# Layers 2 and 3 write one-hot selections to memory, layer 4 reads them instead of making them

### What does this kernel compute?

```python
h = relu(layernorm(x)); x = x + L0(h, edge_index)                       # layer 1: attention
h = relu(layernorm(x)); x = x + L1(h, src, dst)                         # layer 2: means and a GRU
#   a_in = segment_mean(feat_in[src], dst);  a_out = segment_mean(feat_out[dst], src)
h = relu(layernorm(x)); x = x + L2(h, edge_index, edge_type, node_type) # layer 3: means by relation
#   sums = segment_sum(x[src], dst * R + edge_type)
h = relu(layernorm(x)); x = x + L3(h, edge_attr, src, dst)              # layer 4: attention
#   e_att = h[src] @ Ws + edges @ We;   recv = h[dst] @ Wr
#   logits = mish(e_att + recv) @ attn_w
#   w = softmax of logits over the edges of one dst
#   out = segment_sum(w * e_att, dst)
```

### What does the change do?

Two arrays in memory take the selections, one block of 128x512 for each group. In `gather_sum`, SyncE stores `sel` (layer 2) or `selT` (layer 3) four steps after it has gone through the loads of that step, and VectorE writes a buffer of selections again only when its store has ended. In `att_edges`, VectorE's two instructions and the load of the row of node numbers are gone; SyncE loads `selT` in the row's place, and `sel` at a lag of 20 steps, once TensorE has made the sums of the buffer's last use.

```diff
+        self.t_sel = self.scratch("t_sel", (S // B, P, B * P))
+        self.t_selT = self.scratch("t_selT", (S // B, P, B * P))
...
+                def store(at):
+                    if at.k % B == 0:
+                        h = at.k // B
+                        hold(sp, q["selT"] if means else q["sel"], at.n + B)
+                        sp.dma_start((self.t_selT if means else self.t_sel)[bass.ds(at.n // B, 1), :, :]
+                                     .rearrange("o p w -> p (o w)"), (selT if means else sel)[:, h, :])\
+                            .then_inc(stored[h], 16)
+                self.steps(sp, [(0, numbers), (4, store)])
+                for h in range(G):
+                    sp.wait_ge(stored[h], 16 * s.steps // U)
...
                 def front(at):
                     self.refill(dve, at, idx, source, q["idx"], q["order"])
+                    if at.k % B == 0:
+                        hold(dve, stored[at.k // B], at.turn * 16)
                     self.select(dve, at, sel, q["summed"], q["sel"])
...
-            relrow = at.take([P, G, B * P])
...
                 def load(at, t):
-                    self.load_rows(sp, at, self.t_relrow, relrow, q["selT"], landed)
+                    if at.k % B == 0:
+                        h = at.k // B % G
+                        hold(sp, q["target"], at.n + B - U)
+                        sp.dma_start(selT[:, h, :], self.t_selT[bass.ds(at.n // B, 1), :, :].rearrange("o p w -> p (o w)"))\
+                            .then_inc(selT_in[h], 16)
                     r = at.k % U
                     hold(sp, q["projected"], at.n + 1 - U)
                     sp.dma_start(ea[:, r, :], io["edge_t"][bass.ds(t, 1), :, :]
                                  .rearrange("o p d -> p (o d)")).then_inc(loaded[r], 16)
-                self.steps(sp, [(0, load, self.til)], unit=N)
+                def load_sel(at):
+                    if at.k % B == 0:
+                        h = at.k // B % G
+                        hold(sp, q["summed"], at.n + B - U)
+                        sp.dma_start(sel[:, h, :], self.t_sel[bass.ds(at.n // B, 1), :, :].rearrange("o p w -> p (o w)"))\
+                            .then_inc(sel_in[h], 16)
+                self.steps(sp, [(0, load, self.til), (20, load_sel)], unit=N)
...
-                    hold(pe, q["selT"], at.n + 1)
+                    if k == 0:
+                        hold(pe, selT_in[h], at.uses(U) * 16 + 16)
...
-                        hold(pe, q["sel"], at.n + B)
+                        hold(pe, sel_in[at.k // B % G], at.uses(U) * 16 + 16)
...
-                    self.select_turned(dve, at, relrow, landed, selT, q["target"], q["selT"])
...
-                def select(at):
-                    self.select(dve, at, sel, q["summed"], q["sel"])
...
-                                 (18, row), (19, low), (24, select), (25, scale), (32, add, self.blk)], unit=N,
+                                 (18, row), (19, low), (25, scale), (32, add, self.blk)], unit=N,
```

More of the change, by code:

```diff
@@ L1115, in gather_sum @@
         zeroed = self.sem(f"{name}_zeroed")
+        stored = [self.sem(f"{name}_stored{h}") for h in range(G)]
         width = D + R_ if kinds else D
@@ L1158, in numbers @@
                     self.load_rows(sp, at, table, row, used, landed)
-                self.steps(sp, [(0, numbers)])
+                def store(at):
[8 more added lines that the diff above has]
+                    sp.wait_ge(stored[h], 16 * s.steps // U)
             @block.tensor
@@ L1682, in att_edges @@
         loaded = [self.sem(f"ae_loaded{r}") for r in range(U)]
-        landed = [self.sem(f"ae_landed{h}") for h in range(G)]
+        sel_in = [self.sem(f"ae_sel_in{h}") for h in range(G)]
+        selT_in = [self.sem(f"ae_selT_in{h}") for h in range(G)]
         with ExitStack() as c:
```

### What does the profiler show before the change?

The page is one execution under the profiler, slowest core; times in us unless marked ns, Lnnn a source line. Parts: engine busy times, 40 slices in busy tenths (PEclk is TensorE's granted clock), DMA queues, the critical chain, the costliest instruction groups (busy, mean ns, idle before and its releaser), DMA issues. The chain is left out here.

```text
span 7441.5 us, 139030 instructions
## 1 busy us (share of the span) xinstructions
PE 5058.4 (68%) x23150; PEld 4563.5 (61%) x23151; DVE 4213.6 (57%) x12924; ACT 1558.1 (21%) x3946; POOL 4765.1 (64%) x4270
## 2 busy tenths in 40 slices
PE   3999999937777765545555517787777856666665
PEld 2988888837777754444444414367777746666664
DVE  7555555565555541111111135666666669999998
ACT  3000000010000012222222204410000036556654
POOL 0776666427777768888888830057777737767664
PEclk9999999955555556656665659865555568888887
DMA  2433333325544446666666670243434435455553
GB/s 65 101 93 87 85 86 87 75 59 136 133 134 135 133 108 109 108 107 109 108 108 108 107 173 7 79 127 102 104 103 103 103 87 138 133 133 134 132 134 90
DMA packets 696730, 793.37 MB, mean 107 GB/s; under 512 B 105824, under 2 KB 464608, under 8 KB 696576
## 3 DMA queue, kind: packets, MB, share of 16 engines
q1 hardware_dynamic: 407344, 472.81, 22.2%
q0 software_dynamic: 235136, 287.46, 21.7%
q10 hardware_dynamic: 54096, 31.69, 1.6%
HBM read 664.67 MB, written 126.85 MB: 106 GB/s over the span
## 5 line engine op out<-in xcount | busy, mean ns | idle before, releaser
L1333 POOL DMA_INDIRECT t_out<-two_sums,aux x880 | 1368.4, 1555 | 301.9 <-issue 175.7
L688 POOL DMA_INDIRECT aux<-t_rel,aux x831 | 839.1, 1010 | 789.2 <-DVE aux L1195 536.2
L716 POOL DMA_INDIRECT two_sums<-t_sent,two_sums x880 | 907.5, 1031 | 465.2 <-issue 344.3
L688 POOL DMA_INDIRECT two_sums<-t_gat,two_sums x831 | 825.9, 994 | 582.9 <-DVE h_norm L987 248.5
L1375 PE MATMUL so_pe<-h_norm,aux 128*128 x1760 | 567.9, 425 | 815.7 <-DVE aux L743 815.7
L688 POOL DMA_INDIRECT aux<-t_h,aux x831 | 815.0, 981 | 433.4 <-DVE aux L1195 176.9
L1375 PEld LDWEIGHTS so_pe<-h_norm,aux 128*128 128x128 f32 x1760 | 466.4, 321 | 873.5 <-issue 873.5
L1170 PE MATMUL in_sum_p<-aux 128*128 x1760 | 687.0, 494 | 353.7 <-POOLq L687 300.2
L1170 PE MATMUL rel_sum_p<-aux 128*128 x1760 | 686.8, 494 | 147.0 <-POOLq L687 87.2
L1407 DVE COPY aux<-scatter_rows 128x4 int32 (+1 forms) x220 | 40.2, 183 | 1296.2 <-DMA t_out<-two_sums,aux 1296.2
L924 PE MATMUL ge_po<-h_norm 128*128 128x136 f32 x1760 | 703.6, 505 | 57.5 <-DVE h_norm L987 54.7
(11 more groups left out here) (290 smaller groups left out, 10926.8 us busy)
## 6 DMA issues: line engine op xcount, KB each, us to landing
two_sums<-t_relrow SPq DMA_DIRECT2D x660, 256.0 KB, 3.6
two_sums<-t_srcrow SPq DMA_DIRECT2D x220, 256.0 KB
aux<-t_relrow SPq DMA_DIRECT2D x220, 256.0 KB
aux<-t_srcrow SPq DMA_DIRECT2D x220, 256.0 KB
h_norm<-in_edge_t SPq DMA_DIRECT2D x880, 64.0 KB
two_sums<-t_out SPq DMA_DIRECT2D x16, 1700.0 KB, 8.1
t_rel<-aux SPq DMA_DIRECT2D x50, 448.0 KB, 2.5
t_out<-two_sums ACTq DMA_DIRECT2D x8, 1768.0 KB
```

The source lines that it names most:

```text
L688: nc.gpsimd.indirect_dma_start(rows[:, r % R, :], None, table, bass.IndirectOffsetOnAxis(idx[:, r:r + 1], 0))\
L716: self.nc.gpsimd.indirect_dma_start(rows[:, at.k % R, :], None, table, bass.IndirectOffsetOnAxis(idx[:, at.k:at.k + 1], 0))\
L1333: nc.gpsimd.indirect_dma_start(self.t_out[r % TABLES], bass.IndirectOffsetOnAxis(idx[:, r:r + 1], 0), sums[:, r, :], None, compute_op=ALU. ...
```

### How long did it take before?

| | us |
|---|---|
| time, median of 3 runs | 7448.61 |
| the profiled execution's own time | 7443.34 |
| its span in the trace | 7441.5 |
| TensorE busy | 5058.4 (68%) |
| GpSimd (POOL) busy | 4765.1 (64%) |
| VectorE (DVE) busy | 4213.6 (57%) |
| ScalarE (ACT) busy | 1558.1 (21%) |

### Did it help?

Change in run time: -1.7%.

The changed kernel takes 7323.76 us (median of 4 runs, 7316.26 to 7330.56) against 7448.71 us (also of 4 runs), a ratio of 0.9832 with a 95% interval of 0.9815 to 0.9849: 125 us less. The profiled execution's span is 7328.8 us, 113 us less than that of before.

A forecast was written before the change was run, and what follows sets the result against it. The prediction took VectorE to bound layer 4, with GpSimd close behind. From 7449 us it took 121 us gained in layer 4 and added 45 us for stores, about 7373; it predicted 7375 us, range 7300 to 7450.

The forecast's parts named there:

- VectorE bounds layer 4: Layer 4: VectorE is the limiting engine, busy 1319.96 us of a 1470 us stretch, and GpSimd's gathers wait 120.9 us for it.
- not all of its work comes back: Layer 4: GpSimd stands close behind VectorE and ends the layer at about 1252 us, so the gain is about 121 us.
- 257 us of VectorE's work go: Layer 4: removing the selection (150.1 us) and the turned one (106.5 us) takes 257 us of work off VectorE.
- the gain of layer 4 is GpSimd's wait for VectorE, 121 us: Layer 4: of GpSimd's 1372.7 us busy and idle, only the 120.9 us waiting on VectorE can go, about 121 us gained.
- the stores of layers 2 and 3 cost 45 us: Layers 2 and 3: 57.7 MB more lengthens the gathers' waits for their transfers (85.6 and 96.9 us) by a quarter, 45 us.
- The way to the other side: Layer 4 waits for late edge rows, losing nearly all its gain; layers 2 and 3 lose 60 us; about 7490 us; slower 0.13.
- layer 4's DMA share has room: Layer 4: with the DMA share at 0.46, there is room for the one extra block read per group.

### Why was the prediction right in kind, and where its sum was off?

The main cause: VectorE paced layer 4 before the change, busy for 979 of 1050 us in the layer's steady part and waiting for 17, with GpSimd's gathers close behind. Reading the two selections from memory took 210 us off VectorE's busy time. Only about 117 us of it came back in the profiled execution (125 us by the medians), because then GpSimd's own issue of 880 gathers paces the layer: in the steady part GpSimd is occupied by its own work and issue 98% of the time, against 90% before.

**That VectorE bounds layer 4, and that not all of its work comes back.** Right, and shown. The runs set the fall of VectorE's busy time in layer 4 against the fall of the kernel's time. With only the turned selection (`selT`) read from memory they were 101.5 and 102 us (7347.8 us). With only the plain one (`sel`) read, and VectorE's loop moved by 64 instructions, they were 134.0 and 118 us (7331.3 us). With both read they were 210.0 and 125 us (7323.8 us). So the work came back in full until the two engines were level, with GpSimd occupied 97% of the time, and the second selection had little left to free. With both read and half of layer 4's gathers left out they were 219.9 and 222 us (7227.6 us): with GpSimd out of the way, all of the work came back.

In all the kernels that were run a gather occupied GpSimd, work and issue together, for 1.26 to 1.31 us in the steady part: 1.31 before, with the DMA engines busy 0.51 of the time, 1.31 after the change, at 0.69. So this pace was not one of the transfers. Nor did TensorE's clock give the gain: the granted clock, as a mean from 6,000 us to the end, rose from 0.86 to 0.91 of full speed, but with only the turned selection read from memory it was 0.84 and the kernel took 102 us less.

**That 257 us of VectorE's work go.** Too much: this is the sum of the instructions' durations, and consecutive ones overlap. The engine's busy time fell by 210 us. The forecast's sum did not use the term.

**That the gain of layer 4 is GpSimd's wait for VectorE, 121 us.** The size came out (117 us in the trace), its parts not quite: 96.5 of the 120.9 us of wait went, the gathers' stretch shrank by 102 us, and 15 us came from the tail behind the last gather, where VectorE works off the last groups and which the prediction did not count. The prediction also took 1372.7 us, the sum of GpSimd's busy and idle time, for the length of the stage; 97 us of it lie between layer 3's last gather and layer 4's first (5988.0 to 6085.3 us). The stage was 1275 us between its first and last gather, and GpSimd's floor is about 1149 us and not 1252. The gain was not touched by this, as the 97 us stand in both and cancel.

**That the stores of layers 2 and 3 cost 45 us.** The prediction let the gathers' waits for their transfers grow by a quarter. This is the term that was mis-sized: it is 45 of the 51 us by which the forecast gain of 74 us was too small. With the stores alone, and layer 4 as before, the kernel took 7447.9 us against 7449.8: a ratio of 0.9997, from 10 us less to 4 us more. With them the DMA share of layer 2's stretch rose from 0.48 to 0.68. In the changed kernel it rose to 0.66, and yet the gathers' recorded waits for their own transfers fell (85.6 to 58.8 us in layer 2), while their issue time rose by about as much. Here the wait for transfers was no measure of how much more traffic the stage could bear, and nothing in the rows said that it would grow by a quarter.

**The way to the other side, that loads of edge rows come too late.** The prediction's case for a slower kernel was that the new load of the plain selection holds up the edge rows behind it in SyncE's queue. TensorE does wait for edge rows after the change: its weight loads wait 36.8 us in 1050 us. But this does not pace the layer: with half of the gathers left out and all the loads kept, those waits were longer (53.6 us in 950 us, against 33.0 with all gathers) and the kernel was 96 us faster.

**That layer 4's DMA share has room.** Right as far as the runs show: it rose from 0.46 to 0.62, and no run shows a loss from it.

What stays open: why the stores move gather time from waiting to issue. It goes with them: when layer 3 alone stored, layer 3's waits for transfers fell from 96.9 to 69.2 us and its issue time rose from 110.0 to 138.5, and layer 2's stayed near theirs (85.6 to 83.8, and 128.4 to 133.0).

### What carries over to other kernels?

Work taken off the engine that paces a stage comes back only until the next engine is level with it; read that engine's own busy and issue time in the steady part of the stage, without the idle time ahead of its first instruction. Size the work that goes by the engine's busy time, and not by the sum of durations, where instructions overlap. When two removals overlap in this way, try each alone: one of them may bring most of the gain with less traffic. And before a variant with a changed loop is judged slower, look at the idle time of the first instruction of each turn: 64 instructions ahead of the loop were worth 131 us here.

### What did the runs show of the hardware that was not expected?

Where an engine's code lay cost more here (131 us) than the change under study gave (125 us). In the kernel that loaded only the plain selection VectorE stood still at each return to the head of its loop, up to 5.7 us before the first instruction of the turn, 93.3 us in 21 turns, and some more before two instructions behind it (27.4 us). In the same 1050 us 112 instruction packets were loaded, 0.92 MB, against 7 in the changed kernel. With 64 instructions of waits that had long been satisfied put ahead of the loop, and nothing else, the standstill was gone (8.0 us in 21 turns) and the time fell from 7462.2 to 7331.3 us. The Trainium skill, "Runtime: NRT & Kernel Launch", section "Instruction fetch mechanics", says that a taken branch whose target isn't in the two pages of code that an engine holds forces a fetch before execution goes on. The standstill at the loop's return, its instruction packets and the effect of the shift agree with that; the traces do not show the pages themselves, nor whose code a packet holds, so that the standstill is such a fetch is not shown beyond this, and which positions are bad was not settled.

A second point is how much store traffic went unnoticed: layers 2 and 3 each wrote 220 blocks of 128x512 f32, and with these stores alone the DMA engines' share in layer 2 went from 0.48 to 0.68 and the time did not move (a ratio of 0.9997, 0.9987 to 1.0006).
